# Products of constants on PE at 44 places where it waits

**Profile.** One profiled execution on the slowest core, in us unless ns is written; L12 is line 12 of the kernel. 1 busy time (PEld: TensorE's weight loads), 2 busy tenths in 40 slices (PEclk: granted clock), 3 DMA queues, 4 the chain that ended last, 5 costly groups with the idle time before them and its releaser, 6 DMA issues.

```text
span 364.8 us, 5801 instructions
## 1 busy us (share of the span) xinstructions
PE 309.8 (85%) x2146; PEld 162.4 (45%) x2146; DVE 271.5 (74%) x679; ACT 213.9 (59%) x260; POOL 82.6 (23%) x138
## 2 busy tenths in 40 slices
PE   3679999999998987487767788978999999999990
PEld 1555455687685554364512111444222333555530
DVE  2785776553497888689998686969989865379995
ACT  3626785758677864635943547787788998201200
POOL 4431221010110465209251141611110120010101
PEclk9995999999999996556975558989999999999996
DMA  6910000000000000000000000000000000000000
GB/s 213 429 82 2 1 3 3 0 0 3 0 2 2 0 3 0 0 2 1 2 0 2 1 0 0 2 0 2 0 2 0 2 4 0 2 0 0 1 29 29
DMA packets 1899, 7.47 MB, mean 20 GB/s; under 512 B 208, under 2 KB 336, under 8 KB 1488
## 3 DMA queue, kind: packets, MB, share of 16 engines
q1 hardware_dynamic: 1872, 7.11, 5.1%
HBM read 6.58 MB, written 0.52 MB: 19 GB/s over the span
## 4 chain that ended last, share of the span: by engine, by line
PE 55%; DVE 18%; ACT 11%; issue 10%; POOL 3%; DMA 1%; POOLq 0%; SPq 0%; ACTq 0%; DVEq 0%
PE ring_ps L584 28%; PE out_ps L584 13%; DVE mx L1142 8%; ACT pT L926 5%; PE ring_ps L683 4%; PE misc_ps L584 3%; PE misc_ps L718 3%; DVE ACC L1318 3%; DVE ACC L991 2%; POOL pT L552 2%; PE misc_ps L768 1%; ACT hid L954 1%; DMA wa<-in_wa 1%; ACT qT L918 1%; ACT qT L910 1%
## 5 line engine op out<-in xcount | busy, mean ns | idle before, releaser
L926 ACT ACTIVATE pT<-ring_ps 128x1024 f32<-128x1024 f32 (+1 forms) x96 | 94.8, 1024 | 36.0 <-PE ring_ps L584 32.7
L1142 DVE TENSOR_REDUCE mx<-ring_ps 128x2 f32<-128x1024 f32 (+1 forms) x96 | 99.3, 1075 | 15.8 <-PE ring_ps L584 15.1
L584 PE MATMUL ring_ps<-XT,f 128*128 128x512 f32 x96 | 43.9, 599 | 0.0
L513 POOL TENSOR_TENSOR rstd<-var,consts 128x4 f32<-128x4 f32 x14 | 14.8, 1056 | 126.9 <-DVE var L1009 66.5
L584 PE MATMUL out_ps<-pT,V 128*32 128x512 f32 x256 | 40.3, 673 | 0.1
L584 PE MATMUL ring_ps<-kT,qT 48*128 48x512 bf16 x128 | 27.0, 438 | 7.6 <-ACT pT L926 3.7
L552 POOL TENSOR_SCALAR pT<-pT 77x1024 f32<-77x1024 f32 x8 | 23.1, 2897 | 44.3 <-ACT pT L926 44.3
L584 PE MATMUL ring_ps<-f,hid 128*128 128x512 f32 (+1 forms) x96 | 31.9, 487 | 0.0
L584 PEld LDWEIGHTS ring_ps<-f0y,hid 128*128 128x128 f32 x256 | 29.7, 192 | 2.4 <-issue 1.9
L584 PE MATMUL ring_ps<-f0y,hid 128*128 128x128 f32 x256 | 30.6, 277 | 0.0
L584 PE MATMUL ring_ps<-qT,kT 51*128 51x512 bf16 x128 | 25.0, 420 | 3.9 <-DVE mx L1142 2.0
(11 more groups left out here) (184 smaller groups left out, 460.2 us busy)
## 6 DMA issues: line engine op xcount, KB each, us to landing
f<-in_f SPq DMA_DIRECT2D x1, 1669.0 KB, 15.2
f<-in_f SPq DMA_DIRECT2D x1, 1028.0 KB, 8.7
f0y<-in_f0y SPq DMA_DIRECT2D x1, 1024.0 KB, 10.7
X<-in_x SPq DMA_DIRECT2D x2, 256.0 KB, 4.7
wb<-in_wb SPq DMA_DIRECT2D x1, 512.0 KB, 11.5
rows<-in_rows SPq DMA_DIRECT2D x1, 512.0 KB, 11.5
trig<-in_trig SPq DMA_DIRECT2D x1, 512.0 KB, 11.9
out<-ACC SPq DMA_DIRECT2D x2, 256.0 KB, 2.0
```

Of the source, the lines that this page charges most:

```text
L513: return pool.tensor_tensor(out, a, c, op)
L584: return nc.tensor.matmul(out, lhsT, rhs, start=start, stop=stop)
L926: nc.scalar.activation(probs_buf(layer, i, kt)[0:parts_, 2 * half:2 * half + 2, :], ring_ps[ring.buf(step)][0:parts_, :, :], ACT.Exp, scal ...
L1142: V_.tensor_reduce(dst, src, AX.X, ALU.max).then_inc(ring.read_sem(step), 1)
```

**Starting point.**

| | us |
|---|---|
| median of three runs | 366.57 |
| lowest, highest | 363.09, 367.57 |
| profiled execution, its own time | 366.73 |
| its span, first to last instruction | 364.8 |
| PE busy in the span | 309.8 |
| DVE busy | 271.5 |
| ACT busy | 213.9 |
| POOL busy | 82.6 |
| mean granted clock of PE | 0.883 of full |

**Task.**

```python
x = x + _L0_xattn_ref(_layernorm(x, axis=-1), ctx_1024, ctx_1024, ...)   # 16 heads of 8, keys: 77 rows of ctx
x = x + _L0_ffn_ref(_layernorm(x, axis=-1), ...)     # 8 experts of 256, the two best of a router
x = x + _L1_xattn_ref(ctx_1024, _layernorm(x, axis=-1), ...)   # 16 heads over ctx, then a layer norm
x = x + _L1_ffn_ref(_layernorm(x, axis=-1), ...)     # self-attention with rotary positions, 512 keys, then gated experts
```

**Change tried.** Two tables name steps and numbers of products. A step in `KEPT_BUSY` (17 steps, 52 products) first waits for its own buffer, then multiplies `identb` with itself, four times side by side (512 columns), into that buffer as often as the table says, and then waits for its data and goes on as before; its own products overwrite the buffer. To allow this the wait for the buffer stands ahead of the wait for data in all these kinds of steps. A step in `FILLED` (27 steps, 35 products; all are SMAX or ST) first waits until the last step of the small bank has been read, and multiplies the same constants into `misc_ps`; only then it waits for its unit of the ring. No other engine's program and no DMA changes, and `ORDER` stays.

```diff
--- before.py
+++ after.py
@@ -68,6 +68,17 @@
 ACT_MTR = (1, 2)
 ACT_QT = (0,)
 ACT_KT = (0,)
+KEPT_BUSY = {("QP", 0, 0): 2, ("QT", 0, 0, 0): 3, ("MTR", 0, 0): 1, ("MTR", 0, 1): 2, ("PV", 1, 2, 0): 3,
+             ("PV", 1, 3, 0): 1, ("XT", "n2", 1): 2, ("QP", 1, 1): 2, ("QT", 1, 1, 0): 11, ("SMAX", 1, 4, 0, 0): 4,
+             ("MTR", 1, 4): 1, ("ST", 1, 5, 0, 0): 3, ("QT", 2, 0, 0): 5, ("KT", 0, 0): 1, ("MTR", 2, 0): 4,
+             ("ST", 2, 1, 0, 0): 3, ("QT", 2, 1, 0): 4}
+FILLED = {("SMAX", 0, 1, 0, 1): 1, ("SMAX", 0, 2, 0, 0): 1, ("SMAX", 0, 2, 0, 1): 1, ("SMAX", 0, 3, 0, 1): 1,
+          ("SMAX", 1, 1, 0, 0): 2, ("SMAX", 1, 7, 0, 1): 2, ("SMAX", 2, 0, 1, 0): 1, ("SMAX", 2, 0, 1, 1): 1,
+          ("ST", 1, 7, 0, 0): 2, ("SMAX", 2, 0, 3, 1): 2, ("ST", 1, 7, 0, 1): 1, ("SMAX", 2, 1, 0, 0): 1,
+          ("SMAX", 2, 1, 0, 1): 1, ("SMAX", 2, 1, 1, 1): 1, ("ST", 2, 0, 2, 0): 1, ("ST", 2, 0, 2, 1): 1,
+          ("SMAX", 2, 1, 2, 1): 1, ("SMAX", 2, 1, 3, 0): 3, ("SMAX", 2, 2, 1, 0): 1, ("SMAX", 2, 2, 2, 0): 2,
+          ("SMAX", 2, 2, 3, 0): 1, ("SMAX", 2, 2, 3, 1): 1, ("SMAX", 2, 3, 2, 1): 2, ("ST", 2, 3, 0, 1): 1,
+          ("SMAX", 2, 4, 2, 0): 1, ("ST", 2, 3, 2, 0): 1, ("ST", 2, 3, 2, 1): 1}
 SCALE = (DH ** -0.5, 1.0, DH ** -0.5)
 
 
@@ -588,12 +599,29 @@
                 if unit.reused(step):
                     pe.wait_ge(*unit.free(step))
 
+            def keep_busy(step, ps):
+
+                moving = identb[:, :].unsqueeze(1).broadcast_to([P, 4, P])
+                for _ in range(KEPT_BUSY.get(step, 0)):
+                    mm(ps, identb[:, :], moving)
+
+            def fill(step):
+
+                if step not in FILLED:
+                    return
+                before = [s for s in schedule[:schedule.index(step)] if "misc" in psum_uses(s)]
+                pe.wait_ge(*misc.read(before[-1]))
+                moving = identb[:, :].unsqueeze(1).broadcast_to([P, 4, P])
+                for _ in range(FILLED[step]):
+                    mm(misc_ps[:, :], identb[:, :], moving)
+
             def XTstep(step, kind, b):
 
+                wait_free(misc, step)
+                keep_busy(step, small_ps(step))
                 if kind[0] == "z":
                     heads = [s for s in schedule if s[0] == "OTR" and s[1] == int(kind[1]) and s[2] // GR == b]
                     pe.wait_ge(*misc.read(heads[-1]))
-                wait_free(misc, step)
                 for t in range(T):
                     if kind[0] != "z":
                         normed, count = after("NORMR", "r1", b) if kind == "fl" else after("NORM", kind, b)
@@ -654,18 +683,20 @@
 
             def KTC(step, layer, b):
 
+                wait_free(ring, step)
+                keep_busy(step, ring_ps[ring.buf(step)][:, 0, :])
                 pe.wait_ge(*after("SPLITC", layer))
                 pe.wait_ge(*after("DUPC", layer))
-                wait_free(ring, step)
                 ps = ring_ps[ring.buf(step)][:, :, :].bitcast(BF16)
                 for p in range(HP):
                     last = nc.tensor.transpose(ps[:, 0, p * CP:p * CP + C], kcat[0:C, 2 * layer + b, p, :], identb[0:C, 0:C])
                 last.then_inc(ring.full_sem(step), 1)
 
             def KT(step, b, u):
+                wait_free(ring, step)
+                keep_busy(step, ring_ps[ring.buf(step)][:, 0, :])
                 pe.wait_ge(*after("SPLITK", b))
                 pe.wait_ge(*after("DUPK", b))
-                wait_free(ring, step)
                 ps = ring_ps[ring.buf(step)][:, :, :].bitcast(BF16)
                 for t in range(2):
                     for p in range(HP):
@@ -686,12 +718,14 @@
             def SMAX(step, layer, i, part, u):
 
                 b, g = divmod(i, GR)
+                fill(step)
+                wait_free(ring, step)
+                keep_busy(step, ring_ps[ring.buf(step)][:, 0, :])
                 if i % GR == 0 and part == 0 and u == 0:
                     for k in range(2):
                         pe.wait_ge(*ring.read(("QT", layer, b, k)))
                     for k in range(2 if layer == 2 else 1):
                         pe.wait_ge(*ring.read(("KT", b, k) if layer == 2 else ("KTC", layer, b)))
-                wait_free(ring, step)
                 ps = ring_ps[ring.buf(step)]
                 if layer == 2:
                     pr = 2 * g + u
@@ -740,12 +777,14 @@
 
 
                 b, g = divmod(i, GR)
+                at = outs.index((layer, i))
+                if kt == 0:
+                    if at:
+                        pe.wait_ge(*after("OC", *outs[at - 1]))
+                    keep_busy(step, out_ps[:, :])
                 if layer == 2 and i % GR == 0 and kt == 0:
                     pe.wait_ge(*after("KV", b))
                     pe.wait_ge(*ring.read(("KV", b)))
-                at = outs.index((layer, i))
-                if kt == 0 and at:
-                    pe.wait_ge(*after("OC", *outs[at - 1]))
                 for j in range(HG):
                     if j % 2 == 0:
                         st = ("ST", layer, i, kt, j // 2)
```

**Predicted.** PE, slowed by its granted clock at half, was taken as the bound. From 366.7 us, less 10.9 for kept clock, plus 1.0 for restarts and 0.3 at the start, came 357.1 us, range 350.5 to 365.5 (8 in 10).

**Outcome.** Change in run time: -4.1%.

The changed kernel takes 351.39 us, median of four runs (349.13 to 352.50), against 366.65 before (the three runs of the table above and the profiled one): ratio 0.9593, 95% interval 0.9508 to 0.9678. The forecast was 357.1 us with 350.5 to 365.5, so the time lies 0.9 us above the lower end of that range; the gain is 15.3 us where 9.5 were forecast. The profiled execution has a span of 350.5 us, 14.3 less than before.

The account below looks back on a forecast made before the run.

Parts of the forecast that it names:

- A: Low-clock stretch of PE, 26.69 to 36.93 us before the change; keeping full clock there was put at 3.2 us gained.
- C: Low-clock stretch, 187.12 to 217.84 us before the change; full clock put at 4.2 us gained, limited by DVE.
- Two signs named for being right: KV 0 near 2.0 us; C shorter by 3 to 5 us, with DVE near 0.89 busy.
- How much of it comes: Share of the five stretches' summed gain expected to arrive: three quarters of 14.5 us, that is 10.9 us.
- B: Low-clock stretch, 139.33 to 170.05 us before the change; full clock put at 4.5 us gained.
- E: Low-clock stretch, 241.73 to 245.14 us before the change; full clock put at 1.4 us gained.
- D: Low-clock stretch, 221.25 to 224.66 us before the change; full clock put at 1.2 us gained.
- Restarts: Cost of PE restarting behind a product at the 44 places, put at 1.0 us between bounds of nothing and 4.9.
- the start: Early products at half clock overrun their waits: 0.3 us cost; an earlier clock rise, up to 1.6 us, was left out.
- DVE's takeover: Rival: PE is early everywhere but DVE has little room in B and C, so 359.4 us; chance 0.18.
- Short fills do nothing: Rival: only products in the two longest waits, QT 1 1 0 and QT 2 1 0, work; 365.2 us, chance 0.15.
- The overrun at a low clock: Rival: clock is not lifted, products cost 0.42 us each and outlast the wait at 18 places; 371.5 us, chance 0.07.

Follow-up runs that it names:

- e1: The changed kernel with both tables empty, so no products and only the order of the waits differs from before: 367.80 us, ratio 1.0015 to before.
- e9: The changed kernel with only the 12 products of layer 0, ahead of and at the start of A: 364.55 us, ratio 0.9960 to before.
- e11: The changed kernel with only the 30 products ahead of and in C: 360.08 us, ratio 0.9826 to before.
- e5: The changed kernel with all 87 products at 128 columns instead of 512: 363.18 us, ratio 0.9869 to before.
- e10: The changed kernel with only the 29 products of B: 363.80 us, ratio 0.9903 to before.
- e6: The changed kernel plus 40 products, 5 ahead of each of 8 FH steps where PE is never idle at full clock: 358.90 us, ratio 0.9811 to before.
- e8: The changed kernel with its 87 products made of a tile of zeros instead of the unit matrix: 350.88 us, ratio 0.9576 to before.
- e4: The changed kernel with only the products in the two longest waits, 11 ahead of QT 1 1 0 and 4 ahead of QT 2 1 0: 367.13 us.
- e2: The changed kernel with only the 52 products where PE awaits data, without the 35 ahead of ring units: 358.25 us, ratio 0.9732 to before.
- e7: The changed kernel with more products where its clock was still low, at the start and around B: 350.15 us, ratio 0.9560 to before.

**Why the prediction was right, and what it mis-sized.**

**The bound and the mechanism** were right. PE's clock was the cause: without products the time and the troughs stay (e1), with them in A or C that stretch alone shortens (e9, e11), their width counts, not their being there (e5), and one program takes 5 us more when its mean clock is lower by 0.02 (e10). The added work, put at 0.22 us each, measured 0.21 to 0.22 (e6). The waits moved cost nothing, as priced (e1). The readers of the small bank were not late: each of the fills started with no idle time ahead of it, as at 226.20 behind SMAX 2 3 2 0. Two signs named for being right failed: KV 0 stayed at 3.65 us, and C got shorter by more than 5, with DVE above 0.89.

**How much of it comes** was the first term mis-sized. I took three quarters of the sum; 78.5 us at half clock became 10.2, so 87% of them. Where the clock holds throughout (e8) the five stretches gave 2.59 + 5.06 + 6.27 + 1.08 + 1.48 = 16.5 us, where 14.5 were put; the changed kernel got 14.5, or 88%, of these. That this is the sum as it was put, without its three quarters, is chance: sizes put too low by 2.0 us and a dip in B that cost 2.0 us cancel. What held and what fell did not follow the busy share that I leaned on: ahead of 136.30 PE was busy 5.42 of 6.80 us, a share of 0.80 and near the 0.77 that I worked out, and the clock fell, while with 4.13 of 5.30 in E (0.78) it held. The pair from e4 and e2 above says the same: equal work and equal waits close by, and the clock falls in one alone.

**The term of C** was the second: 4.2 us put, of which three quarters, 3.1, counted; 6.3 measured. Of the 3.6 us by which the five stretches beat the forecast, C has 3.1. I held DVE to its share of the stretch 245 to 300, 0.887. It got busier than that: 23.58 of 25.56 us (0.92), and its maxima hardly wait for PE any more. From the groups by line over the steps of C in the table, 188.43 to 218.92 before, then 183.14 to 207.36 after:

```profile
L1142 DVE TENSOR_REDUCE mx<-ring_ps 128x2 f32<-128x1024 f32 x15 | 17.6, 1214 | 5.0 <-PE ring_ps L584 5.0
...
L1184 DVE TENSOR_REDUCE mx<-ring_ps 128x2 f32<-128x1024 f32 x15 | 17.6, 1216 | 1.4 <-PE ring_ps L595 1.3
```

The pace of the later stretch was no ceiling for C: there PE itself was busy 51.58 of 54.86 us and ACT 45.97, against 19.92 and 12.80 of 25.56 here. The cap from DVE's idle time, 6.4 us, was not passed, but that C came so near to it is partly luck. Busy time over the same steps, before and after, in the columns of the earlier trace rows:

```profile
188.43:218.92 30.49, 23.44 (x102) 4.97 (x102) 24.07 (x42) 12.81 (x16) 7.84 (x15) 0.52 0.00 1
...
183.14:207.36 24.22, 18.93 (x120) 5.26 (x120) 22.30 (x38) 12.80 (x16) 7.08 (x15) 1.00 0.00 1
```

DVE still idles 1.9 us there; its idle time fell by 4.5, and the other 1.8 us of the gain are work of DVE that now runs outside these steps.

**The other terms.** A gave 2.6 where 3.2 was put for a clock that holds, D 1.1 (1.2), E 1.5 (1.4). B gave 3.05; 4.5 was put, and where the clock holds 56.03 us became 50.98 (e8), 5.1 less. Restarts, put at 1.0 us, cost nothing that e6 shows: its groups end as the next step begins. That is among busy steps; behind a wait no run measured it alone. The 0.3 us put for the start are not to be seen: QT 0 0 0 began right behind its three products, but also 0.15 us behind the end of ACT's copy for it, where it was 0.10 before, and CKV 0 to SMAX 0 3 0 0 took 0.08 us less.

**The rivals.** DVE's takeover came true at one place alone, behind KV 0 once B is at full (e7, e8). "Short fills do nothing" fell: of the 4.8 us that it put on the two longest waits e4 shows nothing that can be told from before, and what e2 leaves out, short fills alone, costs 5 us by the ratios. The rival's one point in favour was read too well: at E the clock fell at 241.73, within the wait of 2.02 us that ends at 242.01, and not behind it. The rule of the Trainium skill (TensorE: Matmul & The Clock Gate, section "Why this matters for your kernels") lays the return to the low clock to a spell of idling between bursts. The trace of e4 does not agree: in the 6.8 us ahead of the falls at 26.89, 156.60 and 183.90 its longest waits were 0.76, 1.52 and 0.74 us. The overrun at a low clock shows in one dip, PV 1 3 0 and XT n2 1 from 135.96, and stayed small since the dip was short.

What stays open is why one execution keeps the clock and another does not. The four runs of the changed kernel have mean clocks of 0.967 to 0.982 and take 349.1 to 352.5 us, with nothing in the program that differs; only one of them was traced. Executions of e6 and e8, which have as many products at the same 44 places (e6 has its 40 more ahead of B), show where the difference can lie. B had the low clock for 10.2 us in the changed kernel, 3.4 in e6 and 0 in e8, and took 53.0, 52.2 and 51.0 us. At the start the clock was back at 20.25, 17.02 and 17.45 us, and CKV 0 to SMAX 0 3 0 0 took 19.5, 17.8 and 17.8: the 1.6 us that the prediction named for an earlier rise, and left out of its sum, come in some executions.

**What to carry to other kernels.**

Where PE sets the pace and its granted clock drops between bursts, look first at the many short waits ahead of each fall, and fill them with products of constants into a buffer that the next step overwrites anyway; the price is 0.22 us of PE each, and nothing where a wait covers them. Size the gain stretch by stretch from the same steps at both levels, cap it roughly by the idle time of the next engine in that very stretch (not by its pace elsewhere), and expect most of the gain to come stretch by stretch: the three alone gave 11.5 us of 14.9. Wide products do it, a quarter of the width gave about a third of the gain, and twice as many gave no more. Filling the longest waits alone gave nothing here, and the work just ahead of a step does not tell by itself whether the clock will hold.

**What the runs showed of the hardware.**

Products of zeros keep the clock as well as those of a unit matrix (0.9576 against 0.9593). A product of 512 bf16 columns follows the one before by 0.21 to 0.22 us at full, also among f32 products, with no idle time at the change of weights (e6). With the same PE work and the same waits over the last microseconds the clock fell in one execution and held in another (e4 at 241.93, e2 at 234.16). And the row of the granted clock begins with the first change on record, so it shows full for the start of before though PE ran at half there: QT 0 0 0 and 0 0 1 take 3.62 us at 16.42 of the kernel after, where the record has half, and 3.57 at 15.70 of before, where it has nothing yet.
